# Sixteen-head attention: exponentials seven bodies behind the maxima, the outputs' turn two bodies later after its copy, filler products in three more bodies

### What is the reference?

```python
q, k, v, kp = (heads(x @ W.T) for W in (W_Q, W_K, W_V, W_K_prime))   # 16 heads of 8, 512 tokens
out_std = softmax(q @ k.T / sqrt(8)) @ v
out_p   = softmax(q @ kp.T / sqrt(8)) @ v
out = (alpha * out_std + (1 - alpha) * out_p) @ W_O.T
```

### Which lines change?

Exponential 2e now goes into body e + 7 rather than e + 9. The copy of a finished output out of PSUM follows the exponentials (body 18 rather than 20 for the first), its turn on TensorE stays in body 21, and is now three bodies behind the copy rather than one. ALL_FIVE, from which on five PSUM banks serve the exponentials, goes from 111 to 114. The loop keeps 79 body numbers. The constant products that ran in the bodies before the first exponentials (0 to 8) now run in bodies 0 to 9, the last three of which have exponentials.

```diff
         STEP = 8
         HALF = STEP // 2
-        EXP_AFTER = HALF + 5
+        EXP_AFTER = HALF + 3
         EXPS = STEP * STEPS
         COPY_OUT = EXP_AFTER + STEP + 3
-        TURN_OUT = COPY_OUT + 1
+        TURN_OUT = COPY_OUT + 3
         BODIES = TURN_OUT + EXPS - STEP + 2
...
                     free = (s_split, PROJECT_IN[k] + 1)
-                if e < 0:
+                if e < 3:
                     stir(6, 2)
                 if 3 <= e < EXPS + 3:
```

### What did one profiled run look like?

How to read it: one execution, slowest core, us unless ns; L and a number is a source line. 1 busy time by engine, 2 the same in 40 slices (tenths; PEclk the granted TensorE clock), 3 DMA queues, 4 the chain that set the end, 5 groups by cost and what they waited for, 6 DMA issues and landing times.

```text
span 348.1 us, 6334 instructions; the slowest of 8 cores (338.2 to 348.1 us)
## 1 busy us (share of the span) xinstructions
PE 301.7 (87%) x2266; PEld 173.4 (50%) x2266; DVE 216.4 (62%) x600; ACT 187.1 (54%) x437; POOL 105.1 (30%) x114
## 2 busy tenths in 40 slices
PE   0798999999899999999998998768998786899782
PEld 0684445564334344454454444325677663567671
DVE  3932672236558688879789401789962648995365
ACT  1452032211316677777788663056987536798552
POOL 1622206002028000000000000278982109996301
PEclk9988888888657578888889999999999999999997
DMA  7996000000001101101100000001110001020000
GB/s 164 292 317 242 2 1 3 0 1 0 23 2 31 38 3 26 46 3 33 40 3 2 1 2 2 1 15 31 32 32 1 2 0 28 20 48 17 2 1 30
DMA packets 7167, 13.36 MB, mean 38 GB/s; under 512 B 2000, under 2 KB 3472, under 8 KB 7008
## 3 DMA queue, kind: packets, MB, share of 16 engines
q1 hardware_dynamic: 6704, 12.39, 12.4%
q10 hardware_dynamic: 432, 0.57, 0.7%
HBM read 8.82 MB, written 0.26 MB: 26 GB/s over the span
## 4 chain that ended last, share of the span: by engine, by line
PE 52%; DVE 14%; POOL 11%; issue 10%; ACT 7%; DVEq 3%; POOLq 2%; DMA 1%; ACTq 0%
PE ps L1522 10%; PE ps L1481 7%; PE ps L1338 7%; POOL rn L606 5%; DVE mx L1097 4%; PE ps L1421 3%; PE ps L1507 3%; PE ps L1434 2%; POOL arena L614 2%; PE ps L1488 2%; PE ps L1714 2%; PE ps L1691 2%; PE ps L1702 2%; ACT l_p L851 2%; POOL arena L619 2%
## 5 line engine op out<-in xcount | busy, mean ns | idle before, releaser
L1097 DVE TENSOR_REDUCE mx<-ps 128x1 f32<-128x512 f32 x128 | 80.2, 684 | 22.2 <-PE ps L1481 22.0
L755 ACT ACTIVATE arena<-ps 128x512 f32<-128x512 f32 x128 | 70.0, 592 | 24.3 <-PE ps L1507 22.6
L1481 PE MATMUL ps<-kk,qq 31*128 31x512 f32 x128 | 46.2, 568 | 2.2 <-DVE mx L1097 1.8
L1522 PE MATMUL ps<-arena 128*32 128x256 f32 x512 | 44.6, 438 | 2.0 <-ACT oT L746 2.0
L1507 PE MATMUL ps<-qq,kk 32*128 32x256 f32 x256 | 44.6, 371 | 0.0
L1338 PE MATMUL ps<-mats 128*128 128x512 bf16 x136 | 39.7, 426 | 0.4 <-DVE ln_ve L926 0.4
L1481 PEld LDWEIGHTS ps<-kk,qq 31*128 31x128 f32 x128 | 19.9, 209 | 34.1 <-issue 19.1
L1507 PEld LDWEIGHTS ps<-qq,kk 32*128 32x128 f32 x256 | 28.4, 208 | 4.7 <-ACT arena L755 2.4
L606 POOL TENSOR_TENSOR rn<-ssq,small 128x8 f32<-128x8 f32 x16 | 30.0, 1878 | 1.0 <-DVE ssq L1193 0.8
L851 ACT ACTIVATE l_p<-ps,l_nb,l_sc 128x128 f32<-128x128 f32 x64 | 28.6, 466 | 2.2 <-DVE l_nb L1234 2.2
L1622 PE MATMUL ps<-wqkv_sb,hT 128*128 128x512 f32 x48 | 24.7, 601 | 4.3 <-ACT hT L793 2.5
(11 more groups left out here) (236 smaller groups left out, 542.0 us busy)
## 6 DMA issues: line engine op xcount, KB each, us to landing
arena<-x SPq DMA_DIRECT2D x4, 448.0 KB, 9.9
arena<-arena SPq DMA_DIRECT2D x14, 128.0 KB, 2.2
wqkv_sb<-wqkv SPq DMA_DIRECT2D x1, 1536.0 KB, 12.7
kk<-all_hi SPq DMA_DIRECT2D x12, 64.0 KB, 2.1
fw_sb<-fw SPq DMA_DIRECT2D x1, 682.0 KB, 13.7
wa_sb<-ew_a SPq DMA_DIRECT2D x1, 640.0 KB, 9.7
wd_sb<-ew_d SPq DMA_DIRECT2D x1, 640.0 KB, 12.6
arena<-c_rot SPq DMA_DIRECT2D x1, 512.0 KB, 10.2
```

The source lines that it names most:

```text
L755: act.activation(prob[:, w % 3, j, :], ps[:, exp_bank(m), :], ACT.Exp, scale=HD ** -0.5).then_inc(s_exp, 1)
L1097: dve.tensor_reduce(mx[:, u % 2, t, j:j + 1], ps[:, 3 + n % 3, :], AX.X, ALU.max, negate=True).then_inc(s_amax, 1)
L1481: pe.matmul(ps[:, 3 + n % 3, :], query_half(g, h)[r, t * P:(t + 1) * P], kk[r, g % 2, a, :], start=True, stop=True).then_inc(s_aps, 1)
L1522: last = pe.matmul(ps[32 * j:32 * j + 32, 6, H2 * h:H2 * h + H2], v_aug[:, kt, 4 * (s // 2) + j, :], prob[:, w % 3, j, H2 * i:H2 * i + H2] ...
```

### What were the times without the change?

| what | value |
|---|---|
| median of 3 runs | 350.5 us (349.88 to 351.43) |
| profiled execution | 349.88 us, span of its slowest core (core 4) 348.1 us |
| spans of the cores | 338.2 us (core 6) to 348.1 us (core 4) |
| mean granted TensorE clock | 0.889 (core 4), 0.970 (core 6) |
| busy share of the span, core 4 | PE 87%, DVE 62%, ACT 54%, POOL 30% |
| loop of bodies, core 4 | about 95 to 213 us; core 6 about 90 to 204 us |
| granted clock in the loop, core 6 | 1.00 from 96 to 104 us, 0.50 from 106 to 116 us, 1.00 after 118 us |
| granted clock in the loop, core 4 | 0.50 from 92 to 102 us, 0.81 to 112 us, 0.50 from 114 to 122 us, 0.81 to about 175 us, then 1.00 |

### Faster or slower?

The kernel now needs 1.5% less time.

The changed kernel takes 347.63 us (median of 12 runs, 344.10 to 348.98) where the kernel before takes 352.48 us (14 runs, measured beside it; the three first ones had given 350.5 us). The ratio is 0.9849 with a 95% interval of 0.9796 to 0.9901, so the change is worth 5.3 us of 352.5, between 3.5 and 7.2 us. In some executions the cores of one die run longer at a lower clock than the others: the ratios given with an interval leave these out (the plain medians here differ by 4.9 us), and where no interval is given, too few others were left.

What follows compares the result with a forecast made beforehand. The prediction held that no single engine bounds the loop. Its terms, -3.1 + 0.6 - 1.2 + 0.5 - 2.5 = -5.7 us, gave 344.8 us, range 340.5 to 349.0, with chances of 0.78 faster, 0.13 the same, 0.09 slower.

Steps and rivals of the forecast that it cites:

- Two bodies fewer in the tail: End of the loop: two bodies with exponentials but no maxima, 1.54 us each, go; -3.1 us.
- Head with exponentials in two more bodies: Start of the loop: two bodies gain exponentials and grow from about 1.3 us to 1.5 to 1.7; +0.6 us.
- the table load out of the way: Head: the exponentials' table load, 1.28 us on the chain, runs earlier, hidden behind maxima; about -1.2 us.
- Added constant products: Before and among the first exponentials: pairs of constant products rise by one net; +0.5 us.
- a way to end slower: Changed start prolongs the half-clock stretch by some 14 bodies, costing 7 us: about 352 us; chance of slower 0.09.
- Split of the body with sixteen products and an output's turn: Rounds: long body becomes two moderate ones; 0.35 of VectorE's 1.28 us idle back in each of seven rounds, -2.5 us.
- a smoothing: Rounds: copy and 16 products move two bodies from the output's turn, leaving moderate bodies that three maxima banks bridge better.

### Why was the prediction right, and which of its steps were not?

The prediction said 344.8 us from 350.5, 5.7 us less; measured are 5.3 us less (ratio 0.9849, interval 0.9796 to 0.9901) and a median of 347.63 us. Direction and size came out, but two of its terms missed in opposite directions, so that the sum came so close is in part luck. Of the 2.8 us between 344.8 and 347.63, 2.0 are the kernel before, which took 352.48 us beside the changed one.

**Main cause.** A body is one pass of the loop, a round is eight bodies, and a turn is a transposition on TensorE. The gain has two large parts. Two bodies that had only exponentials are gone from the end of the loop: from the last turn of maxima to the last output's turn the kernel before takes 16.66 us and the changed one 13.60. And the stretch at half clock (granted 0.50) that every core of the kernel before shows behind the first exponentials is gone: from the turn in body 4 to that in body 24 the eight cores take 31.8 to 32.9 us before and 29.8 to 30.0 us after. The added constant products do more than half of that, about 1.3 of 2.4 us in the mean of the cores, and the earlier exponentials the rest: with the products alone in the kernel before, the time fell to 0.9912 of it (0.9869 to 0.9955), and with them alone taken out of the changed kernel the 0.50 was back on all eight cores and the time was 349.53 us, 3.3 us under the kernel before by plain medians, where the changed kernel is 4.9 under it.

**Two bodies fewer in the tail, -3.1 us predicted:** right, 3.06 measured. A tail body of 1.54 us was as long as a full one: TensorE is busy 9.71 of 10 us there, products of constants counted, and VectorE, without maxima, 0.61.

**Head with exponentials in two more bodies, +0.6 us, and the table load out of the way, -1.2 us:** the load does move ahead. On core 0 it runs from 103.48 to 104.76 us and the first exponential starts at 104.77, in body 7, while TensorE is busy 1.98 of the 2 us from 104 to 106; before, it stood in body 9, with TensorE busy 1.56 of 2 us. The Trainium skill, page "ScalarE: Activation LUTs", section "What ACT_TABLE_LOAD costs", gives about 1283 ns for the load alone; the traces agree, with 1.28 us in each. The net of the two terms, -0.6 us, is near what the changed kernel without the added products shows, about -1.0 (30.9 to 31.9 us from body 4 to 24 on cores at a granted clock of 0.81, against 31.9 to 32.9 on such cores before, which have two pairs of products more). The two terms were not measured apart.

**Added constant products (matrix products whose result nobody reads), +0.5 us: wrong, and in sign.** The prediction counted them as work on TensorE, one pair more than before, and did not look at where they stand: in the three bodies that have exponentials but no weighted sums yet. In the kernel before the granted clock falls to 0.50 there, and a body then takes 1.74 us instead of 1.19 to 1.32 at the full clock (core 6). With the products it stays. That is worth 1.4 us on a core of the changed kernel (31.24 us from body 4 to 24 without them, 29.85 with), and 3.1 us of time in the kernel before (1.6 to 4.6 by its interval). The prediction had named the clock only as a way to end slower; it was a way to end faster. That the products hold the clock is shown: in eight profiled kernels, every one of the 32 cores with them kept it in the 14 us from the start of the table load, and every one of the 32 without them was at 0.50 for a while. How they do it is not. A fuller TensorE is not the whole of it: with the products alone, a core busy 1.78 and then 2.00 of 2 us kept the full clock, and in the changed kernel without them a core busy just as much fell to 0.50.

**Split of the body with sixteen products and an output's turn, -2.5 us: mis-sized.** It was read from a core at full clock, where VectorE idles 1.28 us a round, and put at 0.35 us for each of seven rounds. At full clock that size was right, 11.97 to 11.64 us a round. But the cores that set the time run four of the five rounds from body 24 to 64 at a granted clock of 0.81, with TensorE busy more than nine tenths of the time, and there a round fell from 12.67 to 12.53 us: 0.6 to 0.9 us over the five. Nor are there seven such rounds: six turns of outputs, in bodies 21 to 61, meet maxima. With the turn moved away alone (kernel before, body 25) a round without a fall of the clock took 12.50 us, but the clock of all eight cores fell in the rounds, and no gain in the time showed (1.0038, 0.9859 to 1.0217).

**What the step with the turn is for was not seen.** The prediction took the turn's new distance from its copy as a smoothing. It is a condition. Turn of outputs and turn of maxima share one PSUM bank; the change keeps the output's turn in body 21, three bodies ahead of the next turn of maxima, while the copy moves. With the turn following its copy into body 19, the body ahead of a turn of maxima, the changed kernel took 366.03 us, 18 us more than with it in body 21 (each against 352.5 to 352.9 us of the kernel before), since TensorE waited about 2.02 us a round for VectorE to read the bank, and the clock fell again and again. With the turn in body 23, again one body ahead of a turn of maxima but five behind the copy, it took 358.58 us in a single execution, from the same wait. Shifting the exponentials alone, which takes the turn with them into body 19, took 369.56 us.

**Why the terms seen do not add up to the time.** A core that keeps its clock gained about 6.6 us over the loop (111.9 to 105.3 us from body 4 to the last output's turn). But the slowest core counts, and four of eight cores in the changed kernel's profile fall to 0.50 later, at a loss of up to 5 us (core 5: 65.34 us in the rounds against 61.80 on core 0, 15.11 in the tail against 13.60). The new places of the copy and the turn may themselves bring falls in the rounds. Between body 24 and 64 none of the 16 cores fell in the kernel before and in the kernel before with the added products; three did in the changed kernel, two in it without the added products, and all eight when only the turn was moved, to body 25. Why they hit some cores and not others, with the same program, stays open: from 128 to 134 us cores 0 and 5 of the changed kernel were both busy 1.77, 2.00 and 1.93 of each 2 us, and only core 5 then fell.

### What carries over to other kernels?

When a pipeline's lag is changed, list every buffer that two stages share and check for each reuse how many steps lie between the last reader and the next writer: with the added products in both, the same two-body shift took 5.3 us off with the turn held in place and added 13.2 us with the turn following (366.03 against 352.85 us). Products of constants are not only a cost in TensorE's count: in a stretch behind which the granted clock falls, a few of them can be worth more than they take, 1.4 us for three pairs here, and the way to find out is to add and remove them alone. And a possible gain is read from a core that sets the time, at its clock, not from the cleanest-looking one.

### What did the runs show of the hardware?

The clock fell with no long wait ahead of it. In the kernel before, no single wait of TensorE around the table load is longer than 0.44 us in the timeline of core 0, and it is busy 1.56 of 2 us; yet the granted clock went from 0.81 to 0.50 (1.2 GHz, the lower of its two levels) and stayed there for about 10 us. In the changed kernel without the added products the cores at 0.81 were busy 1.86 of the 2 us from the start of the load and fell as well.

In these profiles the level of 0.81 went with pairs of cores, not with the die. In that of the kernel before, cores 6 and 7 ran their rounds at 1.00 while cores 4 and 5 of the same die ran at 0.81; with the constant products alone cores 0, 1, 4 and 5 ran at 1.00 and 2, 3, 6 and 7 at 0.81. The Trainium skill, page "TensorE: Matmul & The Clock Gate", Part 1, says that a current limiter takes the whole die to 13/16 once a third core of it runs dense products. The value agrees, 0.81; the reach does not here, and the measurement decides. Those cores ran the loop faster (59.85 against 62.4 to 62.7 us from body 24 to 64) but none of them set the time.
